# The prologue of a three-stage decoder layer: idle TensorE products during the first norm, another order of the first loads, query copies shared by two engines

**Profile.** How to read it: one execution, slowest core, us unless ns; L and a number is a source line. 1 busy time by engine, 2 the same in 40 slices (tenths; PEclk the granted TensorE clock), 3 DMA queues, 4 the chain that set the end, 5 groups by cost and what they waited for, 6 DMA issues and landing times.

```text
span 533.9 us, 7185 instructions
## 1 busy us (share of the span) xinstructions
PE 505.8 (95%) x2579; PEld 331.7 (62%) x2579; DVE 360.1 (67%) x579; ACT 290.7 (54%) x493; POOL 325.8 (61%) x216
## 2 busy tenths in 40 slices
PE   4999989999999999999999999999997886999997
PEld 3778765645555556555465555655575543799996
DVE  3388884977767878857978742424535997537886
ACT  2867734533557745467756363534547885234452
POOL 2423535776878998979999979667769100203441
PEclk9999999999999999999999999999998578999999
DMA  6222003000000000000000461000291000000000
GB/s 216 80 79 80 1 1 95 1 0 2 0 2 0 2 0 0 1 0 2 1 1 1 158 249 66 0 0 2 77 363 33 0 2 2 0 1 1 2 2 20
DMA packets 11643, 20.60 MB, mean 39 GB/s; under 512 B 1110, under 2 KB 7896, under 8 KB 11224
## 3 DMA queue, kind: packets, MB, share of 16 engines
q1 hardware_dynamic: 11608, 20.15, 11.0%
HBM read 19.88 MB, written 0.26 MB: 38 GB/s over the span
## 4 chain that ended last, share of the span: by engine, by line
PE 83%; DVE 7%; DMA 4%; ACT 3%; SPq 2%; issue 1%; POOL 0%; DVEq 0%; ACTq 0%
PE ACC L1140 22%; PE S L1129 12%; PE S L1130 11%; PE MX L1034 6%; PE ACC L1348 5%; PE S L1304 5%; PE S L1071 4%; PE MX L1048 4%; PE S L1083 4%; DMA sw_sb<-sw_dram 2%; PE S L1004 2%; SPq L367 1%; DVE mpart L754 1%; PE MX L1260 1%; DMA wq_sb<-wq_dram 1%
## 5 line engine op out<-in xcount | busy, mean ns | idle before, releaser
L421 POOL TENSOR_TENSOR sum_p<-sum_p,probs 128x512 f32<-128x512 f32 (+1 forms) x123 | 219.9, 1788 | 48.2 <-ACT probs L568 34.5
L568 ACT ACTIVATE probs<-S 128x1024 f32<-128x1024 f32 x128 | 129.6, 1025 | 124.5 <-PE S L1130 119.8
L1140 PE MATMUL ACC<-probs,V 128*64 128x512 f32 x512 | 120.2, 601 | 0.0
L760 DVE TENSOR_REDUCE mpart<-MX 128x1 f32<-128x512 f32 x126 | 86.8, 691 | 31.3 <-PE MX L1034 30.3
L1129 PE MATMUL S<-Q,K 128*128 128x512 f32 x256 | 106.6, 417 | 0.5 <-ACT probs L568 0.4
L1130 PE MATMUL S<-Q,K 65*128 65x512 f32 x256 | 101.3, 396 | 0.0
L754 DVE TENSOR_REDUCE mpart<-MX 128x2 f32<-128x1024 f32 x49 | 59.9, 1222 | 19.1 <-PE MX L1048 16.9
L1129 PEld LDWEIGHTS S<-Q,K 128*128 128x128 f32 x256 | 48.5, 189 | 38.7 <-issue 25.2
L1140 PEld LDWEIGHTS ACC<-probs,V 128*64 128x64 f32 x512 | 32.6, 136 | 58.6 <-issue 51.8
L806 DVE TENSOR_TENSOR ACC<-ACC,probs 128x512 f32<-128x512 f32 x65 | 45.0, 693 | 31.4 <-ACT probs L568 31.2
L1130 PEld LDWEIGHTS S<-Q,K 65*128 65x128 f32 x256 | 48.4, 189 | 9.2
(11 more groups left out here) (211 smaller groups left out, 904.3 us busy)
## 6 DMA issues: line engine op xcount, KB each, us to landing
w_sb<-w_dram SPq DMA_DIRECT2D x2, 4096.0 KB, 13.7
raw<-ctxT_dram SPq DMA_DIRECT2D x8, 512.0 KB, 3.7
sw_sb<-sw_dram SPq DMA_DIRECT2D x2, 1024.0 KB, 14.8
wq_sb<-wq_dram SPq DMA_DIRECT2D x1, 1024.0 KB, 6.6
wo_sb<-wo_dram SPq DMA_DIRECT2D x1, 1024.0 KB, 5.0
awk_sb<-awk_dram SPq DMA_DIRECT2D x2, 512.0 KB, 5.0
awq_sb<-awq_dram SPq DMA_DIRECT2D x1, 512.0 KB, 3.6
xs<-x_dram SPq DMA_DIRECT2D x1, 256.0 KB, 2.8
```

The source lines that it names most:

```text
L421: nc.gpsimd.tensor_tensor(total[:, cols], total[:, cols], probs[:, T % RING, cols], op=ALU.add).then_inc(psum_added, 1)
L568: nc.scalar.activation(probs[:, T % RING], S[T % 2].rearrange("p u q -> p (u q)"), ACT.Exp, scale=XSCALE).then_inc(probs_ready, 1)
L760: nc.vector.tensor_reduce(mpart[:, c, u:u + 1], MX[:, i % 2, :], AX.X, ALU.max).then_inc(mx_reduced, 1)
L1140: last = mm(ACC[HD * b:HD * b + HD, 0, :], V[:, t, g * HD:g * HD + HD], probs[:, T % RING, b * 512:b * 512 + 512], start=(t == 0), stop=(t ...
```

**Old kernel.**

| what | before |
|---|---|
| median of 3 runs | 535.53 us (535.02 to 536.11) |
| profiled execution | 535.67 us |
| its span in the profile | 533.9 us |
| TensorE busy | 505.8 us (95%) |
| VectorE busy | 360.1 us (67%) |
| ScalarE busy | 290.7 us (54%) |
| GpSimd busy | 325.8 us (61%) |

**Reference program.**

```python
x = x + xattn(layernorm(x), ctx_1024, Wq, Wk, Wv, Wo)   # 16 query heads, 4 key/value heads of width 64
#   q = layernorm(x) @ Wq.T;  k = ctx @ Wk.T;  v = ctx @ Wv.T
#   out = softmax(q k^T / 8) v;  out @ Wo.T
x = x + attn(layernorm(x), ...)                         # two score sets, their softmaxes subtracted
x = x + ffn(layernorm(x), ...)                          # router over 64 experts, top 8, and a shared MLP
```

**Modification.** TensorE runs 15 products of constants (256 columns, results not used) before it waits for the first normalised tokens. The first context chunk is loaded directly behind the query weights, ahead of the key and value weights, and these two get a semaphore each. The first keys wait for the key weights and two query copies instead of everything. ScalarE converts the second context chunk after all four query copies, and makes only the `j = 0` half of the first head group's high queries; VectorE makes the `j = 1` half. The wait for all high queries moves behind the values of the first chunk.

```diff
-            sp.dma_start(wk_sb[:], wk...).then_inc(wkv_in, 16)
-            sp.dma_start(wv_sb[:], wv...).then_inc(wkv_in, 16)
             ctx_v = ctxT.rearrange("(c p) (n s) -> p n c s", p=P, s=CHUNK)
-            for c in range(NCHUNK):
+            sp.dma_start(raw[:, 0], ctx_v[:, 0]).then_inc(ctx_in[0], 16)
+            sp.dma_start(wk_sb[:], wk...).then_inc(wkv_in[0], 16)
+            sp.dma_start(wv_sb[:], wv...).then_inc(wkv_in[1], 16)
+            for c in range(1, NCHUNK):
...
                 copy(qraw[:, 2 * n:2 * n + 2, :], S[n // 2][:, n % 2, :]...).then_inc(q_raw, 1)
-                if n < 2:
-                    context_high(n)
+                if n == 0:
+                    context_high(0)
+            context_high(1)
             act.wait_ge(q_raw, 4)
-            for j in range(2):
-                q_high(0, j)
+            q_high(0, 0)
...
             layer_norm(0)
-            dve.wait_ge(wkv_in, 32)
+            dve.wait_ge(wkv_in[0], 16)
             split(wkh, wkl, wk_sb).then_inc(wsplit, 1)
+            dve.wait_ge(wkv_in[1], 16)
             split(wvh, wvl, wv_sb).then_inc(wsplit, 1)
+
+            Qv = Q1[0].rearrange("p (b j t) -> p b j t", b=2, j=2)
+            dve.wait_ge(q_raw, 4)
+            nc.vector.tensor_copy(Qv[0:HD, :, 1, :], qraw[HD:P, 0:2, :]).then_inc(q_hi, 1)
+            nc.vector.tensor_copy(Qv[HD:P, :, 1, :], qraw[HD:P, 0:2, :]).then_inc(q_hi, 1)
...
             pe.wait_ge(const_ready, 7)
+            idle(S[0][:, 0], 15)
             transposed(xn, xnT_banks, xn_ready, TT, xnT_psum)
...
-            pe.wait_ge(wsplit, 2)
-            pe.wait_ge(q_raw, 4)
+            pe.wait_ge(wsplit, 1)
+            pe.wait_ge(q_raw, 2)
...
             for part in range(2):
                 keys(0, part)
-            pe.wait_ge(q_hi, 4)
+            pe.wait_ge(wsplit, 2)
+            pe.wait_ge(q_raw, 4)
             pe.wait_ge(lam_exp, 1)
             for c in range(1, NCHUNK + 1):
...
                     if part == 0:
+                        pe.wait_ge(q_hi, 4)
                         pe.wait_ge(k_copy, 2 * c - 1)
```

More of the change, by code:

```diff
@@ L287, in build @@
         ACC = ctx.enter_context(nc.psum_tensor("ACC", [P, 2, 512], F32))
-        x_in, wq_in, wkv_in, wo_in = sem("x_in"), sem("wq_in"), sem("wkv_in"), sem("wo_in")
+        x_in, wq_in, wkv_in, wo_in = sem("x_in"), sem("wq_in"), [sem("wk_in"), sem("wv_in")], sem("wo_in")
         ctx_in = [sem("ctx_in0"), sem("ctx_in1")]
@@ L337, in _ @@
             sp.dma_start(wq_sb[:], wq.rearrange("(c p) n -> p c n", p=P)).then_inc(wq_in, 16)
-            sp.dma_start(wk_sb[:], wk.rearrange("(c p) n -> p c n", p=P)).then_inc(wkv_in, 16)
-            sp.dma_start(wv_sb[:], wv.rearrange("(c p) n -> p c n", p=P)).then_inc(wkv_in, 16)
             ctx_v = ctxT.rearrange("(c p) (n s) -> p n c s", p=P, s=CHUNK)
-            for c in range(NCHUNK):
+            sp.dma_start(raw[:, 0], ctx_v[:, 0]).then_inc(ctx_in[0], 16)
+            sp.dma_start(wk_sb[:], wk.rearrange("(c p) n -> p c n", p=P)).then_inc(wkv_in[0], 16)
+            sp.dma_start(wv_sb[:], wv.rearrange("(c p) n -> p c n", p=P)).then_inc(wkv_in[1], 16)
+            for c in range(1, NCHUNK):
                 if c >= 2:
```

**Forecast.** TensorE was taken to bound the path at the query products; 1.9 to 2.7 us from their rate and about 0.3 from a shorter chain gave 2.2 to 3.0 us less, so 533.0 us, range 531.9 to 534.3.

**After the run.** Change in run time: -0.37%.

The changed kernel takes 534.11 us (median of 22 runs, 532.53 to 537.59), the kernel before 536.34 us over the 22 runs beside it (534.57 to 540.1). The ratio is 0.9963 (95% interval 0.9947 to 0.9978): about 2.0 us less, between 1.2 and 2.8. The profiled execution took 534.2 us with a span of 532.4 us, against 533.9 before.

What follows compares the result with a forecast made beforehand.

Steps and rivals of the forecast that it cites:

- The cold start, and not contention with the loads: Query products: the slow part until roughly 13.5 us, about 7 us after TensorE's first work, is TensorE starting cold.
- TensorE is warm some 3.3 us sooner: Ahead of the queries: idle products from about 3.1 us instead of first work near 6.5 us, saving 1.9 to 2.7 us.
- The fast run itself: Query products: all 32 at the fast rate take about 6.9 us, 2.7 us less than 9.63.
- The level: Whole kernel: expected time 533.0 us, range 531.9 to 534.3.
- The chain behind the queries: Last query product to first maximum product: about 4.9 us instead of 5.2, ScalarE setting the pace, about 0.3 us less.
- The loads: Prologue: earlier context chunk brings little; about 536.5 us if it delayed query weights over 3 us and idle products failed.
- The key loop carries the gain on unchanged: Key loop behind the prologue: it passes on the summed saving of 2.2 to 3.0 us unchanged.

**Why the prediction came out as it did.**

The forecast was 533.0 us, a saving of 2.5 us in all, of which 1.9 to 2.7 us through a faster run of the query products and about 0.3 us through a shorter chain behind them. The main cause of the measured 2.0 us (ratio 0.9963, 1.2 to 2.8 us) is the first: TensorE reaches its full rate before or early in the query products. With the fifteen idle products as its only change the kernel before gained as much as with the whole change (ratio 0.9955, 0.9934 to 0.9975), and its query products took 7.17 us instead of 9.63.

- **The cold start, and not contention with the loads: right.** In the changed kernel's profiled launch the first products start about 0.43 us apart, seven of them so, and the later ones 0.22; the two rates stand to each other as the engine's levels of 1.2 and 2.4 GHz. The trace's list of granted clocks begins, at full clock, where the spacing falls: at 11.90 us here, at 13.40 in the kernel before, and within 0.1 us of the fall in all four traces in which it falls among the query products. In the changed kernel's second launch the first products ran at full rate while the loads were at their height (372 GB/s), so the loads don't cause the half rate.
- **"TensorE is warm some 3.3 us sooner": the step that failed.** I read one launch's slow part as a fixed 7 us after the first work and moved it by the idle products' lead. The moment isn't fixed: without idle products the full rate came at 13.40, 11.08 and 14.05 us in three launches, 4.8 to 7.7 us after the first work; with them at 11.90, 7.35, 7.20, 7.60 and 6.86 us in five, 3.8 to 8.8 us after it. The unedited changed kernel took 8.66 us for its queries in one launch and 7.16 in another, the changed kernel without idle products 8.71 and 10.13. In the profiled launch after the change the rate came only 1.5 us sooner, and this term brought 0.97 us (9.63 less 8.66), not 1.9 to 2.7; in the second launch it came 6.5 us sooner and brought 2.47 us. Over all traces it brought about 2.0 us (mean of three launches without idle products 9.49 us, of five with them 7.46). That the whole saving came near the forecast is partly luck: it is an average over such launches, which the working did not foresee.
- **The fast run itself: slightly too short.** I took 6.9 us for 32 products at the full rate, which is four times the 1.73 us of a fast quarter. They take 7.15 to 7.17 us in four launches, as the first quarter then takes 1.97 to 2.00 us. So the term could bring 2.5 us against that launch, not 2.7.
- **The level: the forecast too low, the time still in its range.** The kernel before took 535.53 us in its first three runs and 536.34 in all 22, and the changed kernel's 22 runs spread from 532.53 to 537.59. The time came out at 534.11 us, 1.1 us above the forecast; 0.8 of this is the level of the kernel before, the rest a smaller saving.
- **The chain behind the queries: right, undersized.** I took 5.2 us to shrink to 4.9; it shrank to 4.64. The gap of 0.73 us behind the queries is gone and ScalarE sets the pace, as forecast, but its instructions overlap: the copy of 0.60 and the conversion of 1.05 us take 1.45 us together. Every launch with the changed waits and query copies shows 4.6 us, both launches with the old ones 5.21. This 0.57 us is sure in the traces, and it is the smaller part; the waits and the copies were not tried apart.
- **The loads: no effect shown.** I said that the earlier context chunk brings little, and feared that it could delay the query weights by over 3 us. They came 0.49 us later in the profiled launch (load of 7.08 us instead of 6.59), which cost 0.48 us at the start of the queries. But with the new order the queries began at 8.84, 8.56, 8.04 and 7.94 us in four launches, with the old one at 8.36, 8.26 and 7.88: the scatter is wider than any effect of the order.
- **"The key loop carries the gain on unchanged": right within its scatter.** From the first maximum product to the end of the span it took 510.3 and 510.4 us in two launches of the changed kernel and 510.7 before; over all eight traces 510.3 to 511.2.

The Trainium skill, page "TensorE: Matmul & The Clock Gate", section "What's actually happening", puts it so: "the default state is throttled, and activity releases the throttle". The traces agree: the fifteen idle products themselves ran at half rate, 0.21 us from one start to the next, and full rate followed; four more of them behind the transposes started 0.11 us apart. The same section of the Trainium skill calls the number of cold products "run-variable" for one and the same kernel; here seven query products of the first launch ran at half rate, of the second launch none.

What stays open: the timed ratios of the parts (0.9971 for the change without idle products, 0.9955 for the idle products alone) add up to more than the whole change's 0.9963. Taking the idle products out of the change moved the ratio only from 0.9963 to 0.9971, within either interval, so the times do not show that its gain needs them. The intervals, some 0.8 to 1.1 us to either side, are too wide to size the parts; the sizes above come from the traces, and from eight launches only. Two of these were the fastest of their kernel's runs: 533.39 of twelve without idle products (median 535.27) and 533.04 of ten with them alone (median 534.22). Ten of the changed kernel's 22 runs took 532.53 to 533.34 us, the other twelve 534.02 or more; its two traced launches took 534.2 and 532.55 us and fall one in each group, but whether the moment of the full rate makes the two groups was not traced. Why a launch reaches the full rate early or late was not tried. The two launches of the changed kernel without idle products ran on two chips, so chip and launch are not told apart there.

**What to carry to other kernels.**

When products at the head of a kernel run at half the rate of later ones of the same shape, fill TensorE's wait ahead of them with idle products that end before the first data is ready; here they cost nothing that the traces show, as the transposes behind them started at 6.3 to 6.4 us in every launch, with them or without. Don't size such a gain from one trace: the same kernel's queries differed by 1.5 us between two launches, about the width of the measured gain's own interval (1.2 to 2.8 us). The way behind the queries, by contrast, repeated to within 0.02 us from launch to launch in either order of work (4.63 and 4.64 us after, 5.21 before), so such a gain can be read from a single pair of traces.

**What the hardware showed that was not expected.**

- The full rate's moment differs widely between launches of one unedited kernel with the same work ahead. In one launch it came at 11.90 us, about 9 us after the first idle product at 3.11 us; in the other at 6.86 us, during the transposes that began at 6.29 us (0.88 us for four, against 1.11).
- A granted clock of 1.00 in a row can mean that nothing was recorded. The list of granted clocks begins only at 6.86 to 14.05 us, and the stretches ahead of it ran at half the rate and still read 1.00 in the rows. The cold start is seen in the durations and in where that list begins.
- A 1 MB load issued at the same moment, 1.63 us, landed between 6.50 and 7.08 us later in the four traces where it was waited for, and after 5.9 to 6.4 us in the four where it wasn't. The queries began between 7.88 and 8.84 us, and the order of the loads behind it shows no effect on that.
